# Set-up of three soft-lookup convolutions: constants, masks and padded copy moved into the loops' own blocks

### Which function is being tuned?

```
def _amm(patches, centroids, lut, inv_temp):
    B, D, H, W = patches.shape
    ncb, k, sub = centroids.shape
    v = patches.reshape(B, ncb, sub, H * W).transpose(0, 3, 1, 2)
    scores = 2.0 * jnp.einsum('blcs,cks->blck', v, centroids) - jnp.sum(centroids * centroids, -1)[None, None]
    attn = jax.nn.softmax(scores * inv_temp, axis=-1)
    out = jnp.einsum('blck,cko->blo', attn, lut)
    return out.transpose(0, 2, 1).reshape(B, -1, H, W)

# x: (32, 256, 14, 14); 64 codebooks of 16 centroids (16 codebooks in the third)
x = layernorm over channels of x
out = relu(bn(_amm(x, c1_centroids, c1_lut, c1_invt)))                    # "a": 256 -> 64 channels
out = relu(bn(_amm(extract3x3(out), c2_centroids, c2_lut, c2_invt)))      # "b": 3x3 patches, 64 -> 64
out = bn(_amm(out, c3_centroids, c3_lut, c3_invt))                        # "c": 64 -> 256
# then residual, a mixture of experts, a squeeze-excite layer and a second mixture, none of which is changed
```

### What was edited?

The constants block, the three set-up blocks and the block of the padded copy are gone as blocks; their work stands at the head of each engine's program in the loop block of "a", "b" or "c". The first x chunks are loaded ahead of every constant; centroids and lookup tables of all three convolutions are loaded inside "a". Block-diagonal weights come from one multiplication of the scaled centroids with a small 0/1 mask (32 or 8 columns), so the sixteen selects of `b_sel` and the selects over the spread weights go. The sums of squares for the index weights are matmuls against `row_pair`, that place each group's sum on the rows where it is used, so the index weights take four VectorE instructions and not eighteen. In "b" each patch transfer covers both images of a chunk (9 transfers a chunk, 480 elements in one piece), and waits only for the quarters of the padded copy that it reads; the stores of quarters 1 to 3 are issued by ScalarE.

```diff
         in8 = sb("in8", [128, 2])
+        eq8 = sb("eq8", [128, 16, 8])
+        mod8 = sb("mod8", [128, 8])
+        mask4 = sb("mask4", [128, 32])
+        mask9 = sb("mask9", [128, 8])
+        mask4c = sb("mask4c", [128, 16])
+        row_pair = sb("row_pair", [128, 4, 128])
+        cen = [sb("a_cen", [128, 2, KC]), sb("b_cen", [72, 8, KC]), sb("c_cen", [128, 1, KC])]
+        lut_a = at[:].rearrange("p h c -> p (h c)")[:, 0:8 * WID].rearrange("p (j o) -> p j o", o=WID)
+        lut_b = rz[:].rearrange("p h c -> p (h c)")[:, 0:8 * WID].rearrange("p (j o) -> p j o", o=WID)
+        lut_c = sb("c_lut_s", [128, 2, C])
         lows = sb("lows", [128, 1])
         eps_c = sb("eps_c", [128, 1])
...
         s_iota = sem("s_iota")
-        with nc.Block() as block:
-            @block.sync
-            def _(eng):
-                eng.dma_start(inv[:], invts.partition_broadcast(128)).then_inc(s_const, 16)
-                for b in range(IMGS):
-                    eng.dma_start(gb1[64 * b:64 * b + 64], bn1).then_inc(s_const, 16)
-                    eng.dma_start(gb2[64 * b:64 * b + 64], bn2).then_inc(s_const, 16)
-                eng.dma_start(gb3[:], bn3.rearrange("(h p) k -> p h k", p=128)).then_inc(s_const, 16)
-                eng.wait_ge(s_const, 96)
...
-                bv = b_sel[:].rearrange("p g (a b) -> p g a b", b=KC)
-                for r in range(16):
-                    eng.wait_ge(s_iota, 3 + r)
-                    eng.affine_select(out=bv, in_=bv, compare_op=ALU.not_equal, fill=1.0, base=-8 * r,
-                                      pattern=[[0, 2], [-1, 8], [0, KC]], channel_multiplier=1).then_inc(s_iota, 1)
-                eng.tensor_copy(ones_r[:], ones_c[:].to_broadcast([128, 128]))
...
+        def constants_act(eng):
+
+            eng.dma_start(inv[:], invts.partition_broadcast(128)).then_inc(s_inv, 16)
+            eng.dma_start(cen[0][:], c1T.rearrange("(h p) k -> p h k", p=128)).then_inc(s_cen[0], 16)
+            eng.dma_start(lut_a, lut1.rearrange("(j p) o -> p j o", p=128)).then_inc(s_lut[0], 16)
+            eng.preload_act_table_set("natural_log_exp_and_others")
...
+        def constants_sync(eng):
+
+            eng.dma_start(cen[1][:], c2T).then_inc(s_cen[1], 16)
+            eng.dma_start(lut_b, lut2.rearrange("(j p) o -> p j o", p=128)).then_inc(s_lut[1], 16)
+            for b in range(IMGS):
+                eng.dma_start(cen[2][64 * b:64 * b + 64, 0], c3T).then_inc(s_cen[2], 16)
+            eng.dma_start(lut_c[:], lut3.rearrange("(j p) o -> p j o", p=128)).then_inc(s_lut[2], 16)
+            for b in range(IMGS):
+                eng.dma_start(gb1[64 * b:64 * b + 64], bn1).then_inc(s_const, 16)
+                eng.dma_start(gb2[64 * b:64 * b + 64], bn2).then_inc(s_const, 16)
+            eng.dma_start(gb3[:], bn3.rearrange("(h p) k -> p h k", p=128)).then_inc(s_const, 16)
+
...
+        def constants_pool(eng):
+
+            eng.memset(mean_w[:], 1.0 / C)
...
+            eng.memset(row_pair[:], 0.0).then_inc(s_iota, 1)
+            eng.wait_ge(s_iota, 1)
+            eng.affine_select(out=mask4[:], in_=mask4[:], compare_op=ALU.is_ge, fill=0.0, base=0,
+                              pattern=[[-4, 32]], channel_multiplier=1)
...
+        def constants_pool_late(eng):
...
+            eng.memset(zeros, 0.0).then_inc(s_zero, 1)
...
+        def constants_dve(eng):
+
+            eng.wait_ge(s_inv, 16)
+            eng.tensor_scalar(inv2[:], inv[:], 2.0, None, ALU.mult).then_inc(s_set, 1)
+            eng.wait_ge(s_set, 1)
+            eng.tensor_scalar(inv[:], inv[:], -1.0, None, ALU.mult).then_inc(s_set, 1)
+            eng.wait_ge(s_set, 2)
+
+        def constants_dve_late(eng):
+
...
+            for g in range(2):
+                m = eng.tensor_scalar(b_sel[:, g].rearrange("p (a b) -> p a b", b=KC), mod8[:].unsqueeze(2).to_broadcast([128, 8, KC]),
+                                      in8[:, g:g + 1], None, ALU.mult)
+            m.then_inc(s_go, 1)
...
+            def scale(self, eng):
+
+                eng.wait_ge(s_cen[self.which], 32 if self.which == 2 else 16)
+                KP, i = self.KP, self.which
+                eng.tensor_tensor(self.cc[:], cen[i][:], cen[i][:], ALU.mult).then_inc(self.small, 1)
+                eng.tensor_scalar(self.cw[:], cen[i][:], inv2[0:KP, i:i + 1], None, ALU.mult).then_inc(self.small, 1)
+                eng.wait_ge(self.small, 1)
+                eng.tensor_scalar(self.cc[:], self.cc[:], inv[0:KP, i:i + 1], None, ALU.mult).then_inc(self.small, 1)
+
+            def spread(self, eng):
+
+                shape = [self.KP, self.blocks, self.per, KC]
+                mask = self.mask[0:self.KP].unsqueeze(1).unsqueeze(3).to_broadcast(shape)
+                eng.wait_ge(self.small, 3)
+                eng.tensor_tensor(self.cb[:], self.cc[:].unsqueeze(2).to_broadcast(shape), mask, ALU.mult).then_inc(self.w, 1)
+                eng.tensor_tensor(self.wb[:], self.cw[:].unsqueeze(2).to_broadcast(shape), mask, ALU.mult).then_inc(self.w, 1)
+
+            def sums(self, eng):
+
+                eng.wait_ge(self.w, 1)
+                for q in range(4):
+                    if self.which == 0:
+                        src = self.cb[:, :, 8 * q:8 * q + 8].rearrange("p b a k -> p b (a k)")
+                    elif self.which == 1:
+                        src = self.cb[:, q::4].rearrange("p b a k -> p b (a k)")
+                    else:
+                        src = self.cb[0:64, 0, q % 2 * 8:q % 2 * 8 + 8].rearrange("p a k -> p (a k)")
+                    mm = eng.matmul(self.ps, row_pair[0:min(self.KP, 64) if self.which == 2 else self.KP, q], src,
+                                    start=(q == 0), stop=(q == 3))
+                mm.then_inc(self.cs, 1)
+
+            def indices(self, eng):
+
+                ps = self.ps.rearrange("p (g c) -> p g c", g=self.groups)
+                eng.wait_ge(self.cs, 1)
+                eng.tensor_copy(self.c_hi, ps).then_inc(self.hi, 1)
+                eng.wait_ge(self.hi, 1)
+                eng.tensor_tensor(self.c_lo, ps, self.c_hi.bitcast(F32), ALU.subtract).then_inc(self.hi, 1)
+                eng.scalar_tensor_tensor(out=self.c_tm, in0=self.c_hi.bitcast(F32), scalar=row16[:, 0:1],
+                                         in1=b_sel[:, 0:self.groups], op0=ALU.mult, op1=ALU.add).then_inc(self.hi, 1)
+                eng.wait_ge(self.hi, 3)
+                eng.scalar_tensor_tensor(out=self.ind_w[:], in0=self.c_lo, scalar=row17[:, 0:1],
+                                         in1=self.c_tm, op0=ALU.mult, op1=ALU.add).then_inc(self.ind, 1)
...
-                        eng.dma_start(cen[:], cT).then_inc(S["cen"], 16)
-                        eng.dma_start(lut_s[:], lut.rearrange("(j p) o -> p j o", p=128)).then_inc(S["cen"], 16)
-                        eng.wait_ge(S["cen"], 32)
                         if not first:
-                            eng.wait_ge(S["c"], 1)
-                            eng.dma_start(wb_r[KP:KP + 1].rearrange("p b c -> p (b c)").bitcast(F32),
-                                          c_hi[0:1].rearrange("p b c -> p (b c)").bitcast(F32)).then_inc(S["row"], 16)
-                            eng.wait_ge(S["row"], 16)
...
-                            m = eng.tensor_tensor(cb[:, b], cin, cin, ALU.mult)
-                        m.then_inc(S["w"], 1)
-                        eng.wait_ge(S["w"], 1)
-                        eng.tensor_scalar(cb[:], cb[:], inv[0:KP, which:which + 1], None, ALU.mult).then_inc(S["w"], 1)
-
-                        eng.wait_ge(S["w"], 4)
-                        eng.tensor_copy(wb_r[0:KP], wb[:].rearrange("p b a k -> p b (a k)"))
+                            pad_store(eng, (0,))
+                        for t in range(T):
+                            if first:
+                                if t == 2:
+                                    constants_sync(eng)
+
+                                wait(eng, S["dev"], t - 1)
+                                for h in range(2):
+                                    eng.dma_start(xs[:, t % 2, h].rearrange("p (b w) -> p b w", b=IMGS),
+                                                  x_v[t, :, h]).then_inc(ld[t % 2], 16)
+                            else:
+
+                                wait(eng, S["sc"], 2 * (t - 2))
+                                if t == 1:
+                                    eng.wait_ge(s_pad, 2)
+                                for q in range(PQ if t == 2 else min((t + 1) // TQ, PQ - 1) + 1):
+                                    eng.wait_ge(s_padst[q], 32 if q < PQ - 1 else 48)
+                                for tap in range(9):
+                                    off = (tap // 3) * PADW + tap % 3
+                                    src = ypad_d.ap()[:, off:off + B * PADHW].rearrange("(g c) (t r) -> t c g r", g=8, r=IMGS * PADHW)
+                                    eng.dma_start(pat[t % 3][tap:tap + 64:9].rearrange("p g b r -> p g (b r)")[:, :, 0:PADHW + HH * PADW],
```

(189 more changed lines are left out.)

265 lines of the change are left out of this document (91 added, 174 removed).

### What did one profiled run look like?

The page is one execution under the profiler, slowest core; times in us unless marked ns, Lnnn a source line. Parts: engine busy times, 40 slices in busy tenths (PEclk is TensorE's granted clock), DMA queues, the critical chain, the costliest instruction groups (busy, mean ns, idle before and its releaser), DMA issues. The chain is left out here.

```text
span 2693.8 us, 36717 instructions
## 1 busy us (share of the span) xinstructions
PE 2092.8 (78%) x12844; PEld 1156.8 (43%) x12845; DVE 1411.3 (52%) x2158; ACT 1290.5 (48%) x1634; POOL 974.5 (36%) x725
## 2 busy tenths in 40 slices
PE   2899459999687552778277782799998989899998
PEld 1444235555345442666145551334443434344344
DVE  3566324554456752222155553575858566665753
ACT  0444202222343320111134341788887878788787
POOL 4333121110102655000543300455555555455554
PEclk9999759999796765999588886999999999999999
DMA  1100122220704331555222212555555546456554
GB/s 28 31 25 19 37 53 56 63 62 16 251 29 125 119 97 56 165 174 168 77 66 74 69 39 58 138 149 147 144 150 138 141 121 170 121 149 154 137 137 112
DMA packets 217335, 273.69 MB, mean 102 GB/s; under 512 B 50374, under 2 KB 173846, under 8 KB 217046
## 3 DMA queue, kind: packets, MB, share of 16 engines
q1 hardware_dynamic: 186934, 228.54, 31.6%
q0 software_dynamic: 12288, 25.72, 3.2%
q10 hardware_dynamic: 17952, 17.31, 1.8%
HBM read 202.58 MB, written 68.83 MB: 101 GB/s over the span
## 5 line engine op out<-in xcount | busy, mean ns | idle before, releaser
L2238 ACT ACTIVATE BIG<-psA,b_s 128x1024 f32<-128x1024 f32 x784 | 811.1, 1115 | 224.8 <-PE psA L2182 224.8
L2182 PE MATMUL psA<-x_r,w_r 128*128 128x512 f32 x1568 | 482.7, 430 | 45.4 <-ACT BIG L2238 28.0
L2171 POOL TENSOR_TENSOR BIG<-BIG 128x1024 f32<-128x1024 f32 x147 | 367.3, 2499 | 381.5 <-DVE BIG L2259 183.1
L2259 DVE SCALAR_TENSOR_TENSOR BIG<-psY,b_s,BIG 128x512 f32<-128x512 f32 x392 | 288.6, 747 | 300.9 <-PE psY L2192 271.0
L2182 PEld LDWEIGHTS psA<-x_r,w_r 128*128 128x128 f32 x1568 | 274.1, 192 | 310.8 <-ACT BIG L2238 227.9
L2192 PE MATMUL psY<-BIG,w_s 128*32 128x512 f32 x3136 | 396.2, 619 | 10.4 <-DVE BIG L2275 6.9
L1143 POOL DMA_INDIRECT xg_d<-xnb,SLOT x128 | 131.4, 1026 | 136.1 <-issue 76.6
L2192 PEld LDWEIGHTS psY<-BIG,w_s 128*32 128x32 f32 x3136 | 81.7, 111 | 215.7 <-issue 130.0
L1577 POOL DMA_INDIRECT gath<-yg_d,SLOT x128 | 123.6, 965 | 122.0 <-DVE yn L1586 85.7
L666 DVE TENSOR_REDUCE b_nm<-psN 112x32 f32<-112x512 f32 x128 | 83.1, 686 | 159.8 <-PE psN L574 159.4
L1476 PE MATMUL ps<-BIG,xv 128*128 x528 | 132.9, 395 | 38.9 <-ACT xv L1487 28.0
(11 more groups left out here) (370 smaller groups left out, 3338.7 us busy)
## 6 DMA issues: line engine op xcount, KB each, us to landing
BIG<-wt_d SPq DMA_DIRECT2D x784, 128.0 KB, 2.8
xv<-hs_d SPq DMA_DIRECT2D x196, 128.0 KB, 3.1
xg_d<-ex SPq DMA_DIRECT2D x64, 264.0 KB, 3.5
xv<-xg_d SPq DMA_DIRECT2D x66, 256.0 KB, 2.9
BIG<-ypad_d SPq DMA_DIRECT2D x288, 56.0 KB
xv<-x SPq DMA_DIRECT2D x64, 196.0 KB, 2.6
yg_d<-ex ACTq DMA_DIRECT2D x33, 256.0 KB, 3.2
yg_d<-sq ACTq DMA_DIRECT2D x33, 256.0 KB, 3.3
```

The source lines that it names most:

```text
L2171: eng.tensor_tensor(gacc[:, w % 2], gacc[:, w % 2], gsum[:, a % 2], ALU.add).then_inc(Q["acc"], 1)
L2182: mm = eng.matmul(psA[m % 3][:, b * BLK:(b + 1) * BLK], w1_r[:, m % 16], x_r[:, w % 2, b * BLK:(b + 1) * BLK], start=True, stop=True)
L2238: eng.activation(hid[:, m % 8], psA[m % 3][:], ACT.Gelu, bias=b1_s[:, m % 16:m % 16 + 1]).then_inc(Q["gel"], 1)
L2259: eng.scalar_tensor_tensor(out=dst, in0=psY[use % 2][:], scalar=b2_s[:, g % 4:g % 4 + 1], in1=wb[:, g % 3, b * BLK:(b + 1) * BLK], op0=ALU ...
```

### How fast was the old version?

| what | value |
|---|---|
| time before, median of 3 runs | 2678.6 us (2673.59 to 2702.38) |
| the profiled execution: its time, its span | 2695.49 us, 2693.8 us |
| mean granted TensorE clock | 0.888 |
| constants block | start to 16.7 us |
| set-up of "a" | 16.7 to 41.2 us |
| first x transfer to the end of the last loop step of "a" | 41.2 to about 307 us |
| batch-norm coefficients after "a" done | 310.6 us |
| padded copy block | 310.9 to 324.4 us |
| set-up of "b" | 324.4 to 353.0 us |
| patch transfers of "b" begin | 353.0 us |
| batch-norm coefficients after "b" done | 677.8 us |
| set-up of "c" | 678.1 to 692.7 us |

### What was predicted before the run?

The order of blocks, not any engine's work, was taken to bound the kernel where the change acts, with TensorE idle until set-ups end. Savings of 35 + 39 + 12 = 86 us from 2678.6 gave 2592 us, between 2570 and 2616 us.

### Faster or slower?

The kernel now needs 2.6% less time.

| | before | after |
|---|---|---|
| time, median of 10 runs | 2675.22 us (2661.94 to 2704.35) | 2598.94 us (2591.48 to 2628.57) |
| profiled execution: time, span | 2695.49 us, 2693.8 us | 2603.75 us, 2602.0 us |
| mean granted TensorE clock | 0.888 | 0.891 |
| first VectorE step of "a" begins | 47.32 us | 12.82 us |
| batch norm after "a" to first scores of "b" | 310.62 to 371.08: 60.5 us | 277.49 to 300.87: 23.4 us |

The ratio is 0.974 with a 95% interval of 0.9692 to 0.9788. The kernel became faster by 76 us in the medians, and the interval times the time before, 2675.22 us, allows 57 to 82 us. In the table the batch norm ends with its last VectorE step (310.46 + 0.16 us and 677.63 + 0.16 us before).

A forecast was written before the change was run, and what follows sets the result against it.

The forecast's parts named there:

- The opening of "a": Start of "a": first VectorE step on x waits for VectorE's constants, starting near 12.5 us instead of 47.32 us, saving 35 us.
- GpSimd's masks: In the set-up of "a": the masks were put at 6.4 us.
- The spreads, small constants and casts: In the set-up of "a": two spreads 2.7 us, small constants about 2 us, two casts 1.4 us.
- The opening of "b": Before the first scores of "b": set-up hides behind the padded copy and patches; scores near 332 us, saving 39 us.
- the landing after the last issue: First patch chunk of "b": landing was put at 2.5 us, after the nine issues.
- Nine issues: First patch chunk of "b": nine transfer issues at 0.85 us each make 7.7 us.
- The opening of "c": Start of "c": an earlier ScalarE start, less weights and index weights on VectorE, was taken to save 12 us.
- ScalarE's first step: Start of "c": this step, at 692.75 us before, can begin at 678.1 us.
- 2.5 us for the weights and 1.5 us for the index weights: Start of "c": VectorE needs about 2.5 us for weights first, another 1.5 us for index weights in the first step.
- the steady part of "b": Loop of "b" after its opening: 98% TensorE, so halving its transfers gives nothing.
- The rival: Clock stays at 0.50 for half of the 222 us of "b": about 109 us more, about 2700 us; slower 0.02.
- The restart of the clock: First 27 us of "b" at clock 0.50: stays, perhaps a few us shorter, counted as nothing.

### Why was the prediction right, and where its terms were off?

The cause of the result is shown: the openings of the three convolutions, which lie on the path one behind the other, became shorter by 34.5 us, 37.1 us and 13.5 us. First, the VectorE step that starts "a" moved from 47.32 to 12.82 us. Second, the stretch from the batch norm to the first scores of "b" shrank from 60.5 to 23.4 us. Third, that from the batch norm to the first TensorE work of "c" shrank from 16.0 to 2.5 us. By the score matmuls of the first chunk of "c" the profiled execution was ahead by 697.29 - 614.14 = 83.2 us. That is 2 us less than the three together, mainly since the batch norm after "a" came only 33.1 us earlier. The prediction gave 86 us of gain and 2592 us; the median is 2598.94 us, inside its range of 2570 to 2616 us. The gain of 76 us was missed by 10 us, and 86 us lie above the 57 to 82 us that the runs allow; the time was missed by 7 us only because the median before turned out 3 us lower than the 2678.6 us that the prediction started from.

- The opening of "a" was said to be bound by VectorE's constants, at 12.5 us, and not by x. It began at 12.82 us with no wait ahead of it. With SyncE's constant loads put ahead of x it moved by only 0.6 us. The sum came out with some luck: it began with 6.4 us for GpSimd's masks, but these were ready by 5.5 us, and VectorE waited for the load of the centroids until 6.01 us and then scaled them, so that the spreads began at 7.45 us. The spreads, small constants and casts took 5.4 us instead of 6.1 us, and the two errors nearly cancel.
- The opening of "b" was said to hide its set-up behind the patches, with first scores 21.4 us after the batch norm. The set-up was hidden (VectorE done at 289.2 us, patches landed at 297.65 us), but the scores came 23.4 us after. The term that was mis-sized is the landing after the last issue. Nine issues take 7.5 us (18 took 14.97 us, so 0.83 us each), close to the 7.7 us that were forecast. The 0.85 us for each was not the reading of its source: 95.73 us for 108 issues are 0.89 us, and that stretch holds a wait of 6.0 us for TensorE. The chunk landed 5.2 us behind the last of the nine, where I had put 2.5 us. Fewer transfers did help, but by little: with 18 in the changed kernel the first scores came 3.4 us later. The stores of the later quarters run at the same time: with the patches held back until all stores had landed, the chunk needed 10.2 us from issue to cast instead of 12.7 us.
- The opening of "c" was taken at 12 us. Its own terms don't give that: ScalarE's first step 14.7 us earlier, less 2.5 us for the weights and 1.5 us for the index weights, would be 10.7 us, so the 12 us were near by luck. ScalarE's step did come 14.7 us earlier (15.0 us after the batch norm before, 0.3 us after), but the weights, made beside it, cost only 1.2 us more and the index weights 0.8 us: the first TensorE work gained 13.5 us, and the first score matmuls, which also need the index weights, 697.29 - 677.79 = 19.5 us before against 614.14 - 607.34 = 6.8 us after, so 12.7 us.
- That the steady part of "b" gains nothing from half the transfers held: 217.97 us of TensorE work in 222 us before and after, and with 18 transfers a chunk in the changed kernel the loop still took 306.5 us.
- The rival was a clock that stays low once the pauses are gone. It did not happen: the first 27 us of "b" ran at 0.50 before and after, and the 222 us of its steady part at 1.00 both times. The restart of the clock was not shortened, so counting nothing for it held: in the 23.0 us ahead of the first scores TensorE was busy for 7.2 us, and the clock stood at 0.50.

What the prediction did not separate is how much came from cheaper arithmetic and how much from the order. With the old order of blocks but the new masks, index instructions and 9 patch transfers a chunk the kernel took 2637.92 us, and its openings had won 50 of the 85 us, 4.6 us of them by the shorter first load of patches. So a good half of the gain needed no joining. This division rests on the openings; the intervals of the whole times overlap. The other way round the two halves overlap: with the blocks joined and GpSimd's old selects put back, "b" lost only 0.9 us for 9.5 us of selects, "a" 16.3 us and "c" 4.3 us. "b" has the patches to wait for, and its selects just fitted beside them; "a" and "c" have nothing that long.

What stays open is the step from the 83 us in the openings to the 76 us in the medians. The code behind the convolutions is unchanged, but the time that it takes varies from run to run by more than this difference. In the two profiled executions the lead is 83.7 us where the scatter of tokens begins, 77.0 us where it ends and 91.8 us at the end of the span. So these runs can't tell a small loss there from none.

### What carries over to other kernels?

A set-up between two phases is paid in full when a block's end stands behind it, so take its length from the moment at which the last result of the phase before is known to the first instruction of the next loop, and not from its busy time: here 60.5 us held at most 19.86 us of work on any engine. Ask then what the longest single chain is once all start together (a load, a store and its read back, one engine's constants): only work on that chain is worth making cheaper, and work beside it, like the selects in "b", costs almost nothing as long as it ends first. Transfers that start earlier run beside what is still moving, so give back a part of the head start when you count it: here 2.5 us of 8.2 us.

### What did the runs show of the hardware that was not expected?

The largest single difference between the traces sits in one later stage that this change doesn't touch, in which tokens are routed and scattered with indirect transfers on GpSimd. The instruction's own record, of the kernel before, after, and after with all quarters waited for (duration ns min/median/max, first and last start in us):

```profile
L1143 POOL DMA_INDIRECT xg_d<-xnb,SLOT x128: 952/956/1952, 844.8 to 1071.2; - x128
```

```profile
L1174 POOL DMA_INDIRECT xg_d<-xnb,SLOT x128: 952/956/1953, 761.1 to 994.2; - x128
```

```profile
L1174 POOL DMA_INDIRECT xg_d<-xnb,SLOT x128: 952/957/1957, 763.1 to 971.7; - x128
```

From the first to the last of its 128 instructions it took 226.4, 233.1 and 208.6 us. With one patch transfer for each image it took 208.8 us, with the constants ahead of x 230.5 us. The same code thus differs by 24.5 us. The instructions themselves are not what differs: their median is 0.956 or 0.957 us in the three records. GpSimd waited for VectorE, which works out the tokens' places, for 65.0 us in the kernel after and for 35.5 us with all quarters waited for. What held VectorE up stays open.

This stage accounts for 21.9 of the 25 us between the single times of 2593.66 and 2618.71 us, but it isn't the whole spread. The trace with the constants ahead of x is 15.0 us longer than that of the kernel after, although its scatter is 2.6 us shorter: there the loop of "b" is 4.1 us longer, the later gather of the tokens (242.9 against 237.8 us) 5.1 us, and the second mixture of experts (989.1 against 981.5 us) 7.6 us.

TensorE's clock rose late when "b" opened. The windows show 25.9 us of work in the first 27 us at a granted clock of 0.50 (1.2 GHz), before and after alike. In the kernel after it was still 0.50 at 331 us, 30 us behind the first scores; it stood at 1.00 (2.4 GHz) from 333 to 339 us, fell back to 0.50 by 341 us after two stretches in which TensorE was busy for 1.54 and 1.47 of 2 us, and was at 1.00 for good from about 350 us. The kernel before rose and fell in the same way (1.00 from 406 to 410 us, 0.50 from 414 to 418 us, first scores at 371.08 us). The Trainium skill, "TensorE: Matmul & The Clock Gate", Part 1, puts the rise shortly after sustained matmul work begins. Here it came later than that and did not hold at first, in both kernels alike, and the measurement decides.

In one stretch of the kernel after in which patches alone are moving, the DMA engines are busy to half (from:to, length, busy time and count of TensorE, its weight loads, VectorE, ScalarE and GpSimd, then granted clock, DMA share, GB/s):

```profile
300.00:307.00 7.00, 5.94 (x28) 5.39 (x28) 4.11 (x6) 0.00 (x0) 0.81 (x1) 0.50 0.50 163
```

Each patch transfer writes 8 partitions in 8 groups. The Trainium skill, "DMA: Bandwidth & Descriptors", section "Why a DMA increments its semaphore by 16 and not by 1", passage "How many engines (k)", says that a transfer is spread over the largest number of engines up to 16 that divides the outermost sizes on both sides, which for 8 would be 8 of 16. The share of 0.50 agrees with that as an upper bound. It is no proof: in the kernel before, whose transfers also write 8 partitions but carry half as much, the share was 0.29 while patches alone moved (354 to 367 us). No run here changed that size, so the cause is argued and not shown.
